# A graph attention layer over 200,000 edges: all er runs fetched by seven gathers, and three waits of GpSimd per chunk

## The chip, the cores and the metric

One Trainium2 chip, of which the program uses one core. The time is device microseconds from the first to the last instruction of an execution. The engines are called as in the profile: PE (TensorE; PEld its weight loads), DVE (VectorE), ACT (ScalarE), POOL (GpSimd) and SP (SyncE, which here only issues DMAs).

## The reference, cut to what matters

```python
h = relu(layernorm(x))                                  # 12500 nodes x 64
h_edge = ((h[src] + edge_attr) @ W)                     # 200000 edges, 2 heads x 64
s = leaky_relu(sum(h_edge * attn_l) + er[dst], 0.2)     # er = sum((h @ W) * attn_r), 2 per node
alpha = softmax of s over the edges with the same dst
ft = segment_sum(h_edge * alpha, dst).mean(heads)       # 12500 x 64
out = x + relu(batchnorm(ft) * gamma + beta)
```

The edges are sorted by dst, so 256 edges in a row (a group) touch few nodes, and these lie in a window of 32 nodes that begins at the group's first dst, its base. src is random: each edge's row of h must be gathered.

## The kernel before, in words

The 200,000 edges are cut into 49 chunks (NCH) of 16 groups (CG) of 256 edges, so a chunk has 32 tiles of 128 edges. Three things are made first: h for all nodes, the table h_tab in HBM (64 values of h and two scores per node), and er_tab in HBM (the two er values of each node, flat). Chunks 0 and 1 gather from x instead, since h_tab isn't ready then. Batch norm and the store follow the last chunk. All engines run through the chunks in program order and meet by semaphores alone:

- **POOL** issues one indirect DMA per tile (L576), 32 per chunk, into one of two buffers; `gather` waits for `e_ok` of two chunks earlier. Between tiles `keep_step` puts further waits in: from chunk 6 (LEAD) on `keep_step_late` waits ahead of tile 1 for the turned p of the chunk before last (`p_turned`), ahead of tile 9 for that chunk's sums (`sums_made`), ahead of tile 17 for their adding (`sums_added`), and ahead of tile 25 for the copied scores of the chunk before (`scores_ok`). Chunks 3 to 5 have waits of their own, at tiles 4, 12, 20 and 28; they are the same in both kernels.
- **SP** loads for each chunk the turned edge attributes (`load_bond`, 1 MB, L438), the er runs (`load_own`, L474) and two layouts of dst (`load_dst`, 544 KB, L444 and L447). `load_own(c)` reads 16 base values into registers and issues 16 DMAs of 256 bytes, each the er values of one group's window, into one of 16 partitions of `er_run`. Its order is dst of chunk c, bond of c+1, runs of c+1; dst waits for `er_added`, bond for the buffer's readers.
- **PE**, in chunk c: `far_scores` (L845) ends the row scores; four `turn`s (L811) transpose edge attributes of chunk c+1; `own_turn(c+1)` (L829, 16 small matmuls) turns er runs from 16 rows to 32 window places per group; L889 spreads a factor; L892 turns p, 2 matmuls (`p_turned`); 64 matmuls of L908 form the sums (`sums_made`, after 32 and after 64); then `bond_scores(c+1)` (L820) and `near_scores(c+1)` (L837).
- **ACT** copies the row scores (L699, `scores_ok`) and makes p (L709).
- **DVE** finds the maxima in the rows of scores, makes `scaled` (L1288, waits for `p_turned`), `er_st` and the one-hot of `make_near` (L1152 and L1154, wait for `own_turned`), adds edge attributes to gathered rows (`make_e`, L1008 and L1011, `e_ok`) and adds the sums to `acc` (L1316).

`scores_made` is what L845 signals and what L699 waits for; `scores_ok` is what L699 signals. In `er_st` each er value is put where its group is, and PE multiplies it by the one-hot of dst in L837.

## Time and profile before

| | us |
|---|---|
| median of 3 runs | 2362.96 (2358.36 to 2365.01) |
| the profiled execution | 2351.55 |
| its span, first to last instruction | 2349.8 |
| POOL busy | 1485.7 |
| DVE busy | 1052.5 |
| PE busy | 988.9 |
| ACT busy | 118.4 |

The profiled execution is 11.4 us below the median of the runs. Of its time 1.75 us lie outside the span. An engine's busy time counts instructions only, not the time between them. In the views, "idle before" a group is the time its engine did nothing just ahead of it, and the name behind the arrow is what ended that time; "issue" means that nothing which the profile shows was waited for, "remote" that the releaser isn't among the instructions it could match.

### The profile page before, as it was taken

The page shows a single profiled execution, that of the slowest core. Times are in us where ns is not written, and L with a number is a line of the kernel's source. Part 1 is how long each engine was busy: PE and PEld are TensorE (multiplying, and loading weights), DVE is VectorE, ACT ScalarE, POOL GpSimd, SP SyncE. Part 2 cuts the span into 40 slices and gives each one's busy share as a digit, 9 for nine tenths or more (in the row PEclk, how much of TensorE's full clock was granted, in tenths as well). Part 3 has the DMA queues.
Part 4 walks back from the last instruction along what each step waited for, and adds up shares of the span by engine and source line. Part 5 has one row for each costly group of instructions (what it writes and reads, how often), then busy time and mean ns, then how long its engine had stood idle before and what let it go on. Part 6 is the DMA issues. An engine that isn't in the chain of part 4 may idle for free.

```text
span 2349.8 us, 22337 instructions
## 1 busy us (share of the span) xinstructions
PE 988.9 (42%) x6924; PEld 716.2 (30%) x6924; DVE 1052.5 (45%) x3131; ACT 118.4 (5%) x243; POOL 1485.7 (63%) x1573
## 2 busy tenths in 40 slices
PE   1614463343244335434433433454344335434446
PEld 1503242232232233323322322333233223323335
DVE  5744373443354344434533443444345344434447
ACT  1420000000000000000000000000000000000002
POOL 7466556666666666666666666666666666666660
PEclk9856676676677666656766766666567666665767
DMA  6222232222223222322222232223222222222224
GB/s 177 73 50 51 55 95 52 51 68 64 51 51 80 53 51 51 80 52 51 79 53 50 52 80 52 50 51 79 51 51 79 53 50 51 80 52 51 60 53 111
DMA packets 72398, 149.35 MB, mean 64 GB/s; under 512 B 29854, under 2 KB 32712, under 8 KB 65752
## 3 DMA queue, kind: packets, MB, share of 16 engines
q0 software_dynamic: 50016, 52.85, 14.5%
q1 hardware_dynamic: 21146, 91.29, 11.0%
q10 hardware_dynamic: 1112, 3.73, 0.6%
q8 instruction: 56, 0.92, 0.2%
q14 instruction: 68, 0.56, 0.1%
HBM read 141.16 MB, written 6.60 MB: 63 GB/s over the span
## 4 chain that ended last, share of the span: by engine, by line
issue 44%; PE 23%; another core or an unknown queue 23%; DVE 5%; ACT 1%; DVEq 0%; ACTq 0%
PE po L908 8%; PE p_s L820 6%; PE pt L811 3%; PE p_s L837 2%; PE p_q L762 1%; PE p_s L845 1%; DVE acc L1316 1%; PE p_m L892 1%; PE p_q L769 0%; PE p_m L829 0%; DVE work L1011 0%; ACT pT L709 0%; PE p_m L889 0%; DVE ohT_i L1152 0%
## 5 line engine op out<-in xcount | busy, mean ns | idle before, releaser
L576 POOL DMA_INDIRECT work<-h_tab,srcI x1499 | 1423.4, 950 | 770.7 <-issue 427.6
L908 PE MATMUL po<-scaled,work 128*65 128x64 f32 x3104 | 315.4, 284 | 585.4 <-issue 576.6
L908 PEld LDWEIGHTS po<-scaled,work 128*65 128x65 f32 x3104 | 298.4, 200 | 646.8 <-issue 645.5
L1288 DVE TENSOR_TENSOR scaled<-onehot,p_m 128x2048 f32<-128x2048 f32 x48 | 109.8, 2287 | 767.1 <-remote 766.6
L811 PE MATMUL pt<-ident,work 128*128 128x128 f32 x784 | 180.5, 334 | 308.5 <-issue 304.5
L1316 DVE TENSOR_TENSOR acc<-acc,po 65x64 f32 x776 | 168.8, 217 | 220.4 <-remote 168.5
L820 PE MATMUL p_s<-work,wpair 128*32 128x256 f32 x784 | 226.9, 443 | 41.7 <-issue 41.2
L811 PEld LDWEIGHTS pt<-ident,work 128*128 128x128 f32 x784 | 116.2, 175 | 321.1 <-issue 313.3
L1011 DVE TENSOR_TENSOR work<-work,pt 128x512 f32<-128x512 f32 x196 | 133.1, 679 | 72.4 <-issue 38.3
L820 PEld LDWEIGHTS p_s<-work,wpair 128*32 128x32 f32 x784 | 95.1, 126 | 168.7 <-issue 120.6
L699 ACT ACTIVATE s_raw<-p_s 32x256 f32<-32x256 f32 x49 | 18.3, 374 | 1836.2 <-issue 676.6
L837 PE MATMUL p_s<-ohT_i,er_st 128*32 128x256 f32 x392 | 97.8, 394 | 26.3 <-DVE er_st L1154 22.5
L762 PE MATMUL p_q<-wz,acc 65*125 65x65 f32 x376 | 63.6, 324 | 74.1 <-issue 65.8
L762 PEld LDWEIGHTS p_q<-wz,acc 65*125 65x125 f32 x376 | 58.2, 234 | 83.0 <-issue 83.0
L576 POOL DMA_INDIRECT work<-in_x,srcI x64 | 61.3, 957 | 34.3 <-issue 18.6
L892 PE MATMUL p_m<-ident,pT 32*128 32x32 f32 x98 | 21.0, 266 | 143.0 <-issue 133.6
L1152 DVE TENSOR_TENSOR ohT_i<-ohT_i,p_m 128x1024 f32<-128x1024 int32 x49 | 59.5, 1214 | 20.6 <-remote 20.6
L1235 DVE SCALAR_TENSOR_TENSOR p_r<-s_raw 32x256 f32<-32x256 f32 x49 | 20.6, 421 | 102.6 <-issue 66.4
L837 PEld LDWEIGHTS p_s<-ohT_i,er_st 128*32 128x32 f32 x392 | 44.2, 113 | 71.3 <-DVE er_st L1154 22.6
L1145 DVE TENSOR_TENSOR onehot<-p_m,rel_i 128x1024 f32<-128x1024 f32 x49 | 59.6, 1216 | 0.0
L892 PEld LDWEIGHTS p_m<-ident,pT 32*128 32x128 f32 x98 | 15.2, 190 | 130.6 <-issue 120.9
L829 PE MATMUL p_m<-ident,er_run 16*32 16x4 f32 x784 | 19.0, 188 | 72.8 <-issue 41.5
(189 smaller groups left out, 930.0 us busy)
## 6 DMA issues: line engine op xcount, KB each, us to landing
work<-in_ea_t SPq DMA_DIRECT2D x49, 1024.0 KB
ohT_i<-in_dst_n SPq DMA_DIRECT2D x49, 512.0 KB
work<-h_tab,srcI POOLq DMA_INDIRECT x1499
er_run<-er_tab SPq DMA_DIRECT2D x784, 0.2 KB
h_tab<-acc SPq DMA_DIRECT2D x1, 2887.5 KB
work<-in_x SPq DMA_DIRECT2D x1, 2800.0 KB
out<-work SPq DMA_DIRECT2D x5, 448.0 KB
acc<-in_x ACTq DMA_DIRECT2D x3, 672.0 KB
```

The source lines that it names most:

```text
L576: pool.indirect_dma_start(out=row, out_offset=None, in_=x if c < RAW else h_tab, in_offset=bass.IndirectOffsetOnAxis(ap=srcI[:, c, j, g:g ...
L762: m = mm(z_bank(b)[0:NP_, c0:c0 + F1], view(acc[0:F1, hd, 0:1], [[NR, NP_]], b * ZBL + r), wz[:, hd, :], start=True, stop=True)
L811: m = nc.tensor.transpose(pt[n % 2][:, (j * 2 + i) * P:(j * 2 + i + 1) * P], bt[c % 2][:, 2 * k + i, j * P:(j + 1) * P], ident[:, :])
L820: m = mm(sT_ps, wpair[:, i, :, :].rearrange("p h g -> p (h g)"), bt[c % 2][:, i, :], start=(i == 0), stop=False, skip_group_check=True)
L837: m = mm(sT_ps, er_st[:, b, :, :].rearrange("p h g -> p (h g)"), ohT[:, b, :], start=False, stop=False, skip_group_check=True)
L892: m = nc.tensor.transpose(p_e[:, :, j, :], pT[:, j * P:(j + 1) * P], ident[0:R2, 0:R2])
L908: m = mm(bank[0:F1, w0:w0 + H * WIN], edge[c % 2][:, j, g, :], scaled[:, j * CG + g, :, :].rearrange("p h w -> p (h w)"), start=(j == 0), ...
L1011: v.tensor_tensor(edge[q][:, :, GQ * k:GQ * (k + 1), 0:F], part_h[:, :, :, 0:F], pt[k % 2][:, :].rearrange("p (j g f) -> p j g f", j=EPP, ...
L1145: step(v.tensor_tensor(onehot[:, :, :], view(iota, [[0, CT], [1, WIN]]), view(rel[:, c], [[1, CT], [0, WIN]]), ALU.is_equal))
L1152: also(v.tensor_tensor(ohT, ohT_i[:, :, :], view(tgt[:, c * NB4:(c + 1) * NB4], [[1, NB4], [0, GROUP]]), ALU.is_equal))
L1288: v.tensor_tensor(scaled[:, :, :, :], view(onehot[:, :, :], [[WIN, CT], [0, H], [1, WIN]]), view(p_m[:, 0:H * CT], [[1, CT], [CT, H], [0, ...
L1316: added = v.tensor_tensor(at, at, bank[0:F1, w0:w0 + H * WIN].rearrange("p (h w) -> p h w", h=H), ALU.add)
```

## The change

SP no longer fetches er runs. All of them come at once, before the chunks: after the gathers of chunk 1, POOL waits for er_tab and issues seven indirect DMAs, each of up to 128 rows of 256 bytes, one row per group (784 in all), at offsets that the host gives in `base_o`. PE turns them all once in `own_turn`, 56 matmuls into one PSUM bank, DVE copies them once into `er_all` in SBUF, and `make_near` reads its `er_st` from there. The per-chunk `own_turn`, the 784 small DMAs with their register reads, the DVE step that scaled the offsets, and the waits on `own_in`, `offs_ok` and, per chunk, `own_turned` are gone. In `keep_step_late` the four waits become three: `p_turned` stays at tile 1, `sums_made` moves from tile 9 to tile 12, `sums_added` goes, and `scores_ok` at tile 25 becomes `scores_made` at tile 23.

```diff
@@ -14,6 +14,7 @@
 RAW = 2
 LEAD = 6
 CHUNK = CG * GROUP
+OC = P // CG
 NCH = -(-E // CHUNK)
 NGR = -(-E // GROUP)
 NGP = NCH * CG
...
@@ -25,6 +26,8 @@
 assert FULL + 1 == NGR
 FH = F + H
 NB4 = 4
+NOG = -(-NCH // OC)
+OWC = H * OC * NB4
 EPAD = NGP * GROUP
 NACC = N + WIN
 NP_, NB = 125, 100
...
@@ -93,11 +96,12 @@
         srcI = sb("srcI", [P, NCH, EPP, CG], i32)
         rel_i = sb("rel_i", [P, NCH, EPP, CG], i32)
         rel = rel_i[:, :, :, :].bitcast(f32)
-        er_run = sb("er_run", [CG, 2, WIN, H])
+        er_run = sb("er_run", [P, NOG, WIN, H])
+        er_idx = sb("er_idx", [P, NOG], i32)
+        er_all = sb("er_all", [P, NOG * OWC])
         er_st = sb("er_st", [P, NB4, H, CG])
         own = sb("own", [P, NB4, CG])
         elh = sb("elh", [P, 2, EPP, H, CG])
-        offs = sb("offs", [P, CG], i32)
         raw_mv = sb("raw_mv", [P, 2, EPP, CG])
         ident = sb("ident", [P, P])
         ones = sb("ones", [P, P])
...
@@ -225,7 +229,6 @@
         tgt = p_m[:, 128:128 + NCH * NB4]
         iota = p_m[:, 512 - WIN:512]
         sL = p_r[0:R2, 0:GROUP]
-        own_ps = p_m[:, 336:336 + H * NB4].rearrange("p (h b) -> p h b", h=H)
         odd_ps = p_r[:, 0:1]
         ln_m, ln_r = p_r[:, 0:NB], p_r[:, NB:2 * NB]
         wb_ps = p_q[:, 0:H * F]
...
@@ -454,7 +448,7 @@
                              bass.AP(base_q.tensor, a * NCH * NB4, [[0, WIN], [1, NCH * NB4]])).then_inc(base_in, 16)
             sp.dma_start(rel_i[:, :], dst_l[:, :]).then_inc(dst_in, 16)
             load_dst(0)
-            sp.dma_start(offs[0:NCH, 0:CG], base_l.rearrange("(c g) -> c g", g=CG)).then_inc(offs_in, 16)
+            sp.dma_start(er_idx[:, :], base_o).then_inc(er_idx_in, 16)
             load_bond(1)
 
             sp.wait_ge(er_ok, 1)
...
@@ -466,21 +460,9 @@
             for p0, p1 in zip(PS, PS[1:]):
                 sp.dma_start(h_tab.rearrange("(p b) f -> p b f", b=NB)[p0:p1], hrow[p0:p1]).then_inc(htab_in, 16)
 
-            def load_own(c):
-
-                if c >= 2:
-                    sp.wait_ge(own_turned, c - 1)
-                for g, n0 in enumerate(far_regs(c, 0, CG, N * H * 4, ENG.SP)):
-                    sp.dma_start(er_run[g:g + 1, c % 2, :, :].rearrange("o n h -> o (n h)").bitcast(u8),
-                                 er_bytes[bass.ds(n0, WIN * H * 4)].rearrange("(o n) -> o n", o=1)).then_inc(own_in[c % 2], 16)
-
-            sp.wait_ge(ertab_in, 48)
-            sp.wait_ge(offs_ok, 1)
-            load_own(0)
             for c in range(1, NCH):
                 if c >= 2:
                     load_bond(c)
-                load_own(c)
                 load_dst(c)
 
             sp.wait_ge(sums_made, 2 * (NCH - 1))
...
@@ -559,12 +541,10 @@
 
                 if at == 1:
                     pool.wait_ge(p_turned, c - 1)
-                elif at == 9:
+                elif at == 12:
                     pool.wait_ge(sums_made, 2 * (c - 1))
-                elif at == 17:
-                    pool.wait_ge(sums_added, 2 * (c - 1))
-                elif at == 25:
-                    pool.wait_ge(scores_ok, c)
+                elif at == 23:
+                    pool.wait_ge(scores_made, c)
 
             def gather(c, k):
                 q = c % 2
...
@@ -582,6 +562,14 @@
                 gather(0, k)
             for k in range(NQ):
                 gather(1, k)
+            pool.wait_ge(er_idx_in, 16)
+            pool.wait_ge(ertab_in, 48)
+            er_runs = er_tab.rearrange("(n o) -> n o", o=1)
+            for q in range(NOG):
+                n = min(P, NGP - q * P)
+                pool.indirect_dma_start(out=er_run[0:n, q].rearrange("p n h -> p (n h)"), out_offset=None, in_=er_runs,
+                                        in_offset=bass.IndirectOffsetOnAxis(ap=er_idx[0:n, q:q + 1], axis=0)
+                                        ).then_inc(own_in, 16)
             pool.wait_ge(src_in, 16)
             pool.wait_ge(htab_in, 32)
             for c in range(RAW, NCH):
...
@@ -821,13 +808,16 @@
                            start=(i == 0), stop=False, skip_group_check=True)
                 m.then_inc(bond_scored, 1)
 
-            def own_turn(c):
-
-                pe.wait_ge(own_in[c % 2], 16 * CG * (c // 2 + 1))
-                for a in range(CG // NB4):
-                    for hd in range(H):
-                        m = mm(own_ps[a * WIN:(a + 1) * WIN, hd, :], er_run[:, c % 2, :, hd], ident[0:CG, a * NB4:(a + 1) * NB4],
-                               start=True, stop=True)
+            def own_turn():
+
+                pe.wait_ge(own_in, 16 * NOG)
+                for q in range(NOG):
+                    n, cs = min(P, NGP - q * P), min(OC, NCH - q * OC)
+                    for a in range(CG // NB4):
+                        for hd in range(H):
+                            c0 = q * OWC + hd * OC * NB4
+                            m = mm(po[0][a * WIN:(a + 1) * WIN, c0:c0 + cs * NB4], er_run[0:n, q, :, hd],
+                                   view(ident[0:n, :], [[CG, cs], [1, NB4]], a * NB4), start=True, stop=True)
                 m.then_inc(own_turned, 1)
 
             def near_scores(c):
...
@@ -858,7 +848,7 @@
 
             for k in range(NQ):
                 turn(1, k)
-            own_turn(0)
+            own_turn()
             near_scores(0)
 
             def chunk(c):
...
@@ -884,8 +874,6 @@
                 if RAW <= c + 1 < NCH:
                     turn(c + 1, 1)
                 pe.wait_ge(open_exp, c + 1)
-                if c + 1 < NCH:
-                    own_turn(c + 1)
                 mm(fb_ps, ones[0:1, 0:F1], fexp[:, :], start=True, stop=True).then_inc(open_all, 1)
                 pe.wait_ge(p_ok, c + 1)
                 for j in range(EPP):
...
@@ -1147,16 +1135,12 @@
 
             def make_near(c):
 
-                dve.wait_ge(own_turned, c + 1)
                 dve.wait_ge(near_in, 16 * (c + 1))
                 also(v.tensor_tensor(ohT, ohT_i[:, :, :], view(tgt[:, c * NB4:(c + 1) * NB4], [[1, NB4], [0, GROUP]]),
                                      ALU.is_equal))
-                v.tensor_tensor(er_st[:, :, :, :], view(own_ps, [[1, NB4], [NB4, H], [0, CG]]),
+                v.tensor_tensor(er_st[:, :, :, :], view(er_all[:, :], [[1, NB4], [OC * NB4, H], [0, CG]], c // OC * OWC + c % OC * NB4),
                                 view(own[:, :, :], [[CG, NB4], [0, H], [1, CG]]), ALU.mult).then_inc(near_ok, 1)
 
-            dve.wait_ge(offs_in, 16)
-            step(v.tensor_scalar(offs[0:NCH, 0:CG], offs[0:NCH, 0:CG], float(N), float(H * 4), ALU.min, ALU.mult))
-            signal(offs_ok)
             dve.wait_ge(odd_sum, 1)
             step(v.tensor_scalar(flag_n[:, 0:1], odd_ps[BP:BP + 1], 0.0, None, ALU.is_gt))
 
...
@@ -1179,6 +1163,11 @@
             scored(1)
             for k in range(NQ):
                 make_e(1, k)
+            dve.wait_ge(own_turned, 1)
+            whole = NCH // OC
+            step(v.tensor_copy(er_all[:, 0:whole * OWC], po[0][:, 0:whole * OWC]))
+            step(v.tensor_copy(view(er_all[:, :], [[OC * NB4, H], [1, NCH % OC * NB4]], whole * OWC),
+                               view(po[0][:, :], [[OC * NB4, H], [1, NCH % OC * NB4]], whole * OWC)))
             make_near(0)
             dve.wait_ge(ident_ok, 1)
             step(v.tensor_tensor(fold[:, 0, :].rearrange("p (r f) -> p r f", r=NR), view(ident[:, :], [[0, NR], [1, F]]),
...
@@ -1467,6 +1456,9 @@
                               for g in range(c * CG, (c + 1) * CG)]).reshape(NCH, H * CG, GROUP + 2)
     lay["base_l"] = dst_p[1:1 + EPAD:GROUP]
     lay["base_q"] = dst_p[1:1 + EPAD:GROUP].reshape(NCH, CG // NB4, NB4).transpose(1, 0, 2)
+    base_p = _np.full(NOG * P, N, _np.int32)
+    base_p[:NGP] = lay["base_l"]
+    lay["base_o"] = base_p.reshape(NOG, P).T * H
     lay["ea_t"] = ea_p.reshape(NCH, CG // 2, 2, GROUP, F).transpose(0, 2, 4, 1, 3).reshape(NCH, P, CG // 2, GROUP)
 
     nc = _bacc.Bacc("TRN2", target_bir_lowering=False, num_devices=1)
```

## Rows read from the trace of the kernel before

**Rows 1.** the page: length of the span, busy time and count of each engine
```profile
span 2349.8 us, 22337 instructions
PE 988.9 (42%) x6924; PEld 716.2 (30%) x6924; DVE 1052.5 (45%) x3131; ACT 118.4 (5%) x243; POOL 1485.7 (63%) x1573
```

**Rows 2.** waits of POOL, 330 to 2290 us: us in total, times, longest
```profile
POOL work L576 <- issue: 389.8, 1279, 0.3
POOL work L576 <- remote: 225.2, 62, 4.7
POOL work L576 <- PE po L908: 49.6, 23, 2.3
```

**Rows 3.** windows, gathers of L576 alone: us, busy (count), clock, DMA share, GB/s
```profile
330.00:2290.00 1960.00, 1295.16 (x1365) 0.65 0.25 59
```

**Rows 4.** timeline of POOL, one chunk: start, us, tile [idle before, releaser]
```profile
1039.80 0.95 POOL L576 DMA_INDIRECT work<-h_tab,srcI  x1 [0.30 <-issue]
...
1059.12 0.95 POOL L576 DMA_INDIRECT work<-h_tab,srcI  x1 [4.63 <-remote]
...
1071.06 0.94 POOL L576 DMA_INDIRECT work<-h_tab,srcI  x1 [2.21 <-PE po L908]
```

**Rows 5.** timeline of PE, the same chunk
```profile
1045.22 0.21 PE L892 MATMUL p_m<-ident,pT 32*128 32x32 f32 x1 [2.59 <-issue]
...
1056.42 0.37 PE L811 MATMUL pt<-ident,work 128*128 128x128 f32 x1 [2.43 <-issue]
...
1061.28 6.68 PE L908 MATMUL po<-scaled,work 128*65 128x64 f32 x59 [4.49 <-issue]
...
1070.45 0.34 PE L908 MATMUL po<-scaled,work 128*65 128x64 f32 x1 [0.51 <-issue]
...
1077.89 0.60 PE L845 MATMUL p_s<-ident,elh 128*32 128x128 f32 x4
```

**Rows 6.** timeline of DVE, the same chunk
```profile
1039.05 0.37 DVE L1261 TENSOR_TENSOR mx<-scans 32x256 f32<-32x256 f32 x1
...
1058.89 2.29 DVE L1288 TENSOR_TENSOR scaled<-onehot,p_m 128x2048 f32<-128x2048 f32 x1 [14.35 <-remote]
```

**Rows 7.** timeline of SP, the same chunk
```profile
1034.21 0.44 SPq L438 DMA_DIRECT2D work<-in_ea_t  x1
1035.90 24.14 SPq L474 DMA_DIRECT2D er_run<-er_tab  x16
```

**Rows 8.** timelines of SP, PE, DVE and POOL, 247 to 292 us
```profile
247.30 9.13 SPq L474 DMA_DIRECT2D er_run<-er_tab  x16
...
265.86 0.60 PE L811 MATMUL pt<-ident,work 128*128 128x128 f32 x4
...
287.54 1.98 DVE L1316 TENSOR_TENSOR acc<-acc,po 65x64 f32 x8 [20.75 <-issue]
...
291.95 0.94 POOL L576 DMA_INDIRECT work<-h_tab,srcI  x1 [4.70 <-ACT s_raw L699]
```

**Rows 9.** timelines of POOL and PE, before the first er run is fetched
```profile
57.51 0.94 POOL L576 DMA_INDIRECT work<-in_x,srcI  x1 [0.30 <-issue]
...
59.83 1.85 PE L790 MATMUL p_s<-wlr,onehot 128*125 128x8 f32 x8 [15.67 <-issue]
```

**Rows 10.** timelines of POOL, SP, PE and DVE, 110 to 168 us
```profile
110.61 0.94 POOL L576 DMA_INDIRECT work<-h_tab,srcI  x1 [13.06 <-DMA h_tab<-acc]
...
111.84 31.12 SPq L474 DMA_DIRECT2D er_run<-er_tab  x32
...
139.80 0.41 PE L829 MATMUL p_m<-ident,er_run 16*32 16x4 f32 x16
...
161.22 1.22 DVE L1152 TENSOR_TENSOR ohT_i<-ohT_i,p_m 128x1024 f32<-128x1024 int32 x1 [20.63 <-remote]
...
167.36 1.00 POOL L576 DMA_INDIRECT work<-h_tab,srcI  x1 [12.04 <-ACT s_raw L699]
```

**Rows 11.** groups by line and form, DVE: busy us, mean ns, idle before
```profile
L1154 DVE TENSOR_TENSOR er_st<-p_m,own 128x128 f32<-128x128 f32 x49 | 13.9, 283 | 0.0
```

More of the change, by code:

```diff
@@ L53, in z_upto, with gnn_kernel @@
     return max(0, min(c - LAG + 1 + 2 * (c == NCH - 1), ZIN))
-def gnn_kernel(nc, x, src, dst, ea, w_l, gb_l, src_l, dst_l, dst_pad, dst_n, dst_r, base_l, base_q, ea_t, out):
+def gnn_kernel(nc, x, src, dst, ea, w_l, gb_l, src_l, dst_l, dst_pad, dst_n, dst_r, base_l, base_q, base_o, ea_t, out):
     f32, i32, u8 = mybir.dt.float32, mybir.dt.int32, mybir.dt.uint8
@@ L254, in gnn_kernel @@
         ertab_in = sem("ertab_in")
-        offs_in = sem("offs_in")
-        offs_ok = sem("offs_ok")
-        own_in = [sem(f"own_in{i}") for i in range(2)]
+        er_idx_in = sem("er_idx_in")
+        own_in = sem("own_in")
         own_turned = sem("own_turned")
@@ L374, in tiles_of @@
                     if (c * CG + g) * GROUP + j * P < E]
-        def far_regs(c, o0, o1, last, which):
-            return nc.values_load_multi_w_load_instructions(
-                offs[c:c + 1, o0:o1], engines=[which], min_val=0, max_val=last,
-                skip_runtime_bounds_check_because="src and dst hold numbers of nodes")[1]
-        er_bytes = er_tab.bitcast(u8)
         def gathers_upto(c, k):
@@ L723, in closing @@
                     z_keep(b, zT_made, zT_ok)
-            act.wait_ge(offs_ok, 1)
             for c in range(NCH - 1):
```

## The prediction

> **What bounds the kernel now.** I read the page first: no engine is busy for more than 63% of the span, and the busiest is POOL [rows 1]. So I asked for POOL's waits and for its gathers over the even part of the run, 330 to 2290 us. There 1365 gathers take 1295.2 us, 0.949 us each [rows 3]. Before 1279 of them POOL idles 0.30 us each, which is its own issue [rows 2]. A chunk of 32 gathers thus can't be faster than 32 x (0.949 + 0.305) = 40.1 us. The other 85 gathers come after real waits, 225.2 + 49.6 = 274.8 us in all [rows 2]; less 85 x 0.30 us of ordinary issue that is 249.3 us, and over 1365 / 32 = 42.7 chunks it is 5.84 us per chunk. 40.1 + 5.84 = 45.9 us is the beat of the kernel: POOL gathers all the time and stops twice per chunk. POOL sets the time, and only its stops can be saved.
>
> Where the stops are shows one chunk. POOL stops ahead of tile 1 for 4.63 us (from 1054.5 to 1059.1) and ahead of tile 9 for 2.21 us (1068.85 to 1071.06) [rows 4]; ahead of tiles 17 and 25 it doesn't. The first is the wait for the turned p. Yet PE had ended that transpose at 1045.4 [rows 5], while DVE, which needs the same signal, sat idle for 14.35 us and went on at 1058.9, 4.4 us after POOL had stopped [rows 6]. The work was long done; its signal was not seen. In the same stretch PE issues one matmul per 2.8 us (2.43 idle before a 0.37 one), and from 1061.3 on it does 59 in 6.7 us [rows 5]. So something holds back PE's instructions and signals while POOL gathers without a break, and lets go some 4 us after POOL stops. I call it the hold. The second stop is the same, younger: PE's last sum ends at 1070.8, POOL goes on at 1071.06 [rows 4, 5].
>
> Who causes the hold? Two readings. For SP's er runs: in this chunk the 1 MB load goes out at 1034.2, 16 small DMAs follow from 1035.9 on and take 24.1 us instead of a few [rows 7]; the hold begins in just these microseconds. Against it: SP's last DMA ended at 256.4, PE did its work up to 266.5 at speed, and still DVE waited 20.75 us for the second half of the sums, until 287.5; POOL had stopped at 287.25 [rows 8]. And before any er run was fetched PE stood 15.7 us and resumed at 59.8, after POOL had stopped at 58.5 [rows 9]. So POOL's gathers and PE's bursts are enough for a hold; the er runs may be what starts the one that ends at tile 1.
>
> **The change, part by part.**
>
> *784 small DMAs go.* SP's time is free: it isn't on POOL's beat. Their direct worth is 0. Their indirect worth is the hold of tile 1. If it no longer arises, p's signal arrives when PE ends L892, 9 us before POOL gets to tile 1 (1045.4 against 1054.5), and the stop of 4.63 us becomes 0 (0.3 of issue stays: 4.3 saved). If it arises later and is young when POOL stops, I take the young stop of rows 4, 2.21 us: 2.4 saved. If it arises as before: 0.
>
> *Per-chunk `own_turn` goes.* 16 matmuls that take 0.41 us [rows 10] on the way from the row scores to p. The path to p has 9 us of slack, so 0 on the beat. They are also a burst of 32 PE instructions in 0.4 us just when the hold of tile 1 begins.
>
> *`er_st` reads SBUF.* It took 283 ns from PSUM [rows 11]; as a DVE step it stays at that, under POOL's beat. Bounds: 0, and 49 x 0.28 = 14 us if it ever stood in POOL's way. The row for that is L1261, two SBUF inputs, 0.37 us from 1039.05 on: the gather behind it starts at 1039.80 after the usual 0.30 [rows 4, 6]. I take 0. The Trainium skill, "SBUF — State Buffer", section "Who interferes with whom", says that a DVE instruction with two SBUF inputs contends with a GpSimd instruction that reads SBUF, and `er_st` becomes one. By that the sum would be up to those 14 us higher; the row of this trace speaks against it.
>
> *The stop of the sums moves from tile 9 to tile 12.* The sums end at 1070.8 by PE, POOL would come to tile 12 at 1059.12 + 11 x 1.25 = 1072.9. Without a hold there would be no stop at all: 1.9 saved. But the 85 stops of rows 2 are two in each of 42.7 chunks, so the sums' signal is late every time, and if it is held POOL must stop whenever it comes, with a hold that is 3.75 us older. Bounds for this stop: 0 and 4.63 us, the oldest seen. If the hold of tile 1 is gone, `scaled` and the sums run while POOL still gathers the tiles before 1, so that the sums' hold is some 13 us old at tile 12; I take 3.1 us, between the young 2.21 and the old 4.63.
>
> *`sums_added` goes, `scores_made` at tile 23.* Neither tile 17 nor 25 stopped POOL, so the removal saves 0. L845 ends at 1078.5 [rows 5]; tile 23 comes at 1071.06 + 14 x 1.25 = 1088.6 in the old order, 10 us later. Even with all work behind the sums 3.75 us later, there are 6 us left. I take 0; if that signal is held too, it is a third stop of 1.9 to 4.3 us net.
>
> *Seven gathers more, at the start.* 7 x 1.25 = 8.8 us of POOL, behind chunk 1's gathers and ahead of chunk 2's. There POOL idled 13.06 us for h_tab [rows 10], and er_tab is stored before h_tab. So 0, at worst 8.8.
>
> *The first chunk starts earlier.* SP's first 32 er DMAs run from 111.8 to 143.0; L829 ends at 140.2, DVE sees it at 161.2 after 20.63 us of idling, and POOL stops 12.04 us for chunk 0's scores, until 167.4 [rows 10]. After the change `own_turned` is one early signal. If it is seen at once, POOL's stop goes: 12.04 - 0.30 = 11.7 saved. If it is held as L829's was: 0. I take 11.7.
>
> **Sum.** Chunks 6 to 48 are 43 chunks. Stops now: 5.84 net. Then: at tile 1 a mean of 0 and 1.9 (young, net of issue), 0.95; at tile 12 3.1 - 0.3 = 2.8; together 3.75. Saved 43 x 2.1 = 90 us. With the start: 90 + 12 = 102. 2351.6 - 102 = 2250 for a profiled execution; the median stands 11.4 us above it, so 2261. With the ends of the two stops (0 + 1.4, and 1.9 + 4.3) it is between 43 x 4.4 = 189 saved and 43 x 0.4 = 16 lost, so 2162 to 2367 with the start saved.
>
> **Rivals.**
>
> *A, the same beat.* The hold arises without er runs, as at 267 to 287 [rows 8], and the stops stay 4.6 and 2.2 us. Only the start is saved: 2363 - 12 = 2351, and 0.3 us per chunk either way makes it 2338 to 2364. For it: rows 8 and 9. Against it: the hold of tile 1 begins with the er runs. The Trainium skill, "DMA: Bandwidth & Descriptors", section "Issuing engines are not separate DMA queues", says that the engine which starts a DMA gives only its own issue time, usually small; by it, taking 784 issues from SP, which is idle anyway, changes nothing, which is this rival without the start: 2363.
>
> *B, no hold at all.* Without er runs both stops vanish: 43 x 5.84 = 251, with the start 2363 - 251 - 12 = 2100. Against it: rows 8 and 9.
>
> *C, slower: three stops.* The later pause lets the hold age, PE does `bond_scores` and the row scores late and in a hold of their own, and tile 23, where tile 25 never stopped, becomes a third stop. With the old two it costs 1.9 to 4.3 more per chunk: 43 x 1.9 = 82, less the start 12, gives 2433, at most 2536. It decides as soon as the stops' sum exceeds 5.84 + (12 + 7) / 43 = 6.3 us net per chunk.
>
> **How the numbers follow.** Within 0.3%, 7 us, a change can't be told from none. Chances: the forecast (the stop of tile 1 short or gone) 0.42; A 0.28; B 0.10; C 0.20. A is faster in half of its cases, the same in 0.09 and slower in 0.05 of the total. Faster: 0.42 + 0.10 + 0.14 = 0.66; same 0.09; slower 0.20 + 0.05 = 0.25. The forecast's own range is 2162 to 2367. The whole range leaves out most of B and the upper half of C, 0.09 + 0.10: 2110 to 2435. Both signs stand in it, since the trace doesn't tell what starts the hold.
>
> **What the profile after would show.** Right: L576's waits per chunk sum to about 3.8 us net, none or a 2 us one at tile 1, about 3 us at tile 12, none at tile 23; L1288's idle time far below the 14.35 us of rows 6; the first chunk's L1152 before 150 us. A would show 4.6 us at tile 1 and PE at one matmul per microsecond or slower before it. C would show three waits per chunk. The prediction is wrong if what starts the hold of tile 1 is the 1 MB load issued 1.7 us before the er runs, which I can't part from them in this trace.

## The result: 0.5% slower, and the profile after

The changed kernel takes 2372.22 us (median of 38 runs, 2359.23 to 2381.06), the kernel before 2360.04 us (38 runs, 2346.01 to 2369.48) on the same chips. The ratio is 1.0053, 95% interval 1.004 to 1.0066. The forecast was 2261 us; the direction was wrong. The two profiled executions took 2363.43 and 2351.55 us, each some 9 us below its median.

First the page (span, busy us and counts), which answers to [rows 1]:
```profile
span 2361.7 us, 19286 instructions
PE 991.9 (42%) x6252; PEld 697.5 (30%) x6252; DVE 1057.9 (45%) x3132; ACT 117.0 (5%) x243; POOL 1486.6 (63%) x1580
```
Then POOL's waits and its gathers in the even part, 330 to 2290 us, which answer to [rows 2, 3]:
```profile
POOL work L556 <- issue: 388.3, 1274, 0.3
POOL work L556 <- remote: 221.6, 75, 4.1
POOL work L556 <- PE po L896: 58.6, 10, 8.1
POOL work L556 <- PE p_m L880: 18.7, 1, 18.7
```
```profile
330.00:2290.00 1960.00, 1286.51 (x1360) 0.65 0.25 59
```
3051 instructions are gone and each engine's busy time is within 6 us of before's, the weight loads 19 us less. The beat is still POOL's: in this stretch it gathers 1360 tiles where it gathered 1365, at 0.946 us each. There are still two stops per chunk. What is new is the third line: ten stops for the sums of up to 8.1 us, where the longest was 2.3. The granted clock of this stretch is 0.65 in both kernels, so the clock is no rival here. The line of 18.7 us is tile 1 of chunk 6, the first stop of `keep_step_late`. It still belongs to the start; before has it too, ahead of the window:
```profile
325.20 0.94 POOL L576 DMA_INDIRECT work<-h_tab,srcI  x1 [15.50 <-PE p_m L892]
```
```profile
335.09 0.94 POOL L556 DMA_INDIRECT work<-h_tab,srcI  x1 [18.69 <-PE p_m L880]
```

The timeline of POOL over two chunks, its stops alone (start, us, tile [idle before, releaser]), answers to [rows 4]; the first and third lines are tile 1, the others tile 12:
```profile
746.67 0.94 POOL L556 DMA_INDIRECT work<-h_tab,srcI  x1 [3.90 <-remote]
...
762.27 0.94 POOL L556 DMA_INDIRECT work<-h_tab,srcI  x1 [2.13 <-remote]
...
789.37 0.94 POOL L556 DMA_INDIRECT work<-h_tab,srcI  x1 [1.00 <-remote]
...
810.95 0.94 POOL L556 DMA_INDIRECT work<-h_tab,srcI  x1 [8.11 <-PE po L896]
```
PE and DVE in the same two chunks answer to [rows 5, 6]:
```profile
748.83 5.33 PE L896 MATMUL po<-scaled,work 128*65 128x64 f32 x64 [17.68 <-issue]
...
774.03 0.42 PE L880 MATMUL p_m<-ident,pT 32*128 32x32 f32 x2 [2.03 <-issue]
...
791.53 3.53 PE L896 MATMUL po<-scaled,work 128*65 128x64 f32 x30 [16.04 <-issue]
796.12 0.27 PE L896 MATMUL po<-scaled,work 128*65 128x64 f32 x1 [1.07 <-issue]
799.62 0.26 PE L896 MATMUL po<-scaled,work 128*65 128x64 f32 x1 [3.23 <-issue]
...
807.32 3.35 PE L896 MATMUL po<-scaled,work 128*65 128x64 f32 x29 [1.13 <-issue]
```
```profile
746.44 2.29 DVE L1277 TENSOR_TENSOR scaled<-onehot,p_m 128x2048 f32<-128x2048 f32 x1 [16.50 <-remote]
...
789.14 2.29 DVE L1277 TENSOR_TENSOR scaled<-onehot,p_m 128x2048 f32<-128x2048 f32 x1 [14.85 <-remote]
```
The first chunk is the usual kind. POOL stops for 3.90 us, VectorE sees p at 746.44, and the 64 matmuls of the sums run in one piece, 5.33 us. The second chunk differs. P was turned by 774.45; its signal came at 789.14, when POOL had stood only 0.8 us, so the stop is 1.00. POOL gathers on, the burst starts at 791.53, and after 30 matmuls it crawls: one every 1.4 to 3.5 us. POOL stops at 802.84 for the sums, and PE is let go at 807.32, 4.5 us later. One short stop was paid for with 8.11 us. The pair costs 9.1 us instead of 6.0.

I sorted chunks 7 to 48, 42 of them, by their first stop, in each trace: "late" where p came only after 3.5 us of stop or more, "early" below that. Stops are means in us with the 0.30 of issue in them, first the one at tile 1, then the one for the sums. "Net" is all stops of chunks 6 to 48 less issue, per chunk; the long stop of chunk 6 is in it. Each line is one execution.

| profiled run | late: count (stops) | early: count (stops) | net | span |
|---|---|---|---|---|
| before | 42 (4.54, 1.96) | 0 | 6.15 | 2349.8 |
| changed | 32 (3.93, 2.16) | 10 (2.44, 5.86) | 6.35 | 2361.7 |

The 11.9 us between the two profiled spans are these. The gather of tile 1 in chunk 6 starts at 335.09 instead of 325.20: 9.9 come from the start. From there to the last gather's end it is 1967.4 instead of 1966.5: 0.9, namely 5.3 us more of stops, less 4.4 of shorter gathers. Behind the last gather it is 59.2 instead of 58.1: 1.1. In the even part the 32 late pairs cost 6.10 instead of 6.50 us, which gives 13 us back; the ten early pairs at 8.30 cost 18 more than before's. Had they cost 6.10 as well, 10 x 2.2 = 22 us less, the changed kernel would have been the faster in spite of its start.

One trace of each kernel says little of the start. Up to that gather the code is the changed kernel's in nine of the traces of this document, this one among them, where it comes at 331.8 to 338.2, and before's in four, where it comes at 321.2 to 333.3. The means are 334.3 and 327.0: the start is some 7 us longer, and a part of the 9.9 us may be chance.

The early chunks show how the two stops hang together. In the trace above and in the changed kernel's second one (further down) there are 24, and 60 late ones:

| first stop | chunks | matmuls of the sums before PE is held | second stop |
|---|---|---|---|
| 0.3 to 1.1 | 4 | 30 | 8.1 to 8.8 |
| 1.7 to 1.8 | 2 | 33 | 7.2 |
| 2.5 to 2.6 | 9 | 36 to 38 | 5.8 to 6.1 |
| 3.1 to 3.3 | 9 | 45 or 46 | 4.1 to 4.3 |
| 3.6 to 4.1 | 60 | all 64 | 2.1 to 2.2 |

The start, which was to save 11.7 us, answers to [rows 10]: timelines of POOL and PE.
```profile
100.59 0.94 POOL L570 DMA_INDIRECT er_run<-er_tab,er_idx  x1 [1.47 <-DMA er_tab<-acc]
...
113.31 0.96 POOL L556 DMA_INDIRECT work<-h_tab,srcI  x1 [4.38 <-issue]
...
172.51 1.00 POOL L556 DMA_INDIRECT work<-h_tab,srcI  x1 [14.56 <-ACT s_raw L687]
```
```profile
141.84 0.69 PE L819 MATMUL po<-ident,er_run 128*32 128x32 f32 x33
144.87 0.21 PE L819 MATMUL po<-ident,er_run 128*32 128x32 f32 x1 [2.34 <-issue]
...
163.77 1.41 PE L819 MATMUL po<-ident,er_run 128*32 128x32 f32 x69 [0.44 <-issue]
```
The wait for h_tab (13.06 before) has become 1.47, seven gathers, and 4.38: chunk 2 starts 2.7 us later. And the turn of all runs at once is itself a burst that is caught (its 56 calls stand in the trace as 112 matmuls, as the 32 calls of the sums stand as 64): 33 matmuls, then one per 2.8 us from 144.9 on, and free at 163.77, 5.8 us after POOL had stopped at 157.95. POOL's stop is 14.56 us instead of 12.04.

### The profile page after: what moved, and what is told of

The parts are those of the page before. It is cut to its first block, busy times and chain, and to the rows that moved or that the text cites. A ratio compares the mean times of both kernels' runs of the same rounds, so it can differ in the third digit from the quotient of the medians.

```text
span 2361.7 us, 19286 instructions
## 1 busy us (share of the span) xinstructions
PE 991.9 (42%) x6252; PEld 697.5 (30%) x6252; DVE 1057.9 (45%) x3132; ACT 117.0 (5%) x243; POOL 1486.6 (63%) x1580
## 4 chain that ended last, share of the span: by engine, by line
issue 34%; another core or an unknown queue 30%; DVE 23%; PE 11%; ACT 1%; DVEq 1%; ACTq 0%
DVE acc L1305 4%; PE po L896 4%; DVE work L999 3%; PE p_s L807 2%; DVE ohT_i L1139 1%; DVE onehot L1133 1%; PE pt L798 1%; DVE scans L1225 1%; PE p_s L827 1%; DVE scans L1226 1%; DVE scaled L1277 1%; DVE p_r L1224 1%; DVE mx L1251 1%; DVE mx L1252 1%
## 5 line engine op out<-in xcount | busy, mean ns | idle before, releaser
L807 PE MATMUL p_s<-work,wpair 128*32 128x256 f32 x784 | 267.0, 478 | 92.3 <-issue 88.2
L798 PE MATMUL pt<-ident,work 128*128 128x128 f32 x784 | 159.1, 331 | 55.0 <-issue 51.2
L798 PEld LDWEIGHTS pt<-ident,work 128*128 128x128 f32 x784 | 111.1, 174 | 54.2 <-issue 46.7
L749 PE MATMUL p_q<-wz,acc 65*125 65x65 f32 x376 | 54.1, 289 | 20.1 <-ACT acc L680 12.7
L877 PE MATMUL p_m<-fexp,ones 1*65 1x2 f32 x98 | 16.1, 231 | 104.8 <-issue 70.1
L749 PEld LDWEIGHTS p_q<-wz,acc 65*125 65x125 f32 x376 | 49.1, 201 | 29.3 <-issue 29.3
L877 PEld LDWEIGHTS p_m<-fexp,ones 1*65 1x65 f32 x98 | 11.9, 169 | 117.0 <-issue 77.9
```

What stands on the lines that cost most here:

```text
L749: m = mm(z_bank(b)[0:NP_, c0:c0 + F1], view(acc[0:F1, hd, 0:1], [[NR, NP_]], b * ZBL + r), wz[:, hd, :], start=True, stop=True)
L798: m = nc.tensor.transpose(pt[n % 2][:, (j * 2 + i) * P:(j * 2 + i + 1) * P], bt[c % 2][:, 2 * k + i, j * P:(j + 1) * P], ident[:, :])
L807: m = mm(sT_ps, wpair[:, i, :, :].rearrange("p h g -> p (h g)"), bt[c % 2][:, i, :], start=(i == 0), stop=False, skip_group_check=True)
```

## The experiments

Times are medians, ratios are to the kernel before, measured beside each. "Changed" means the kernel after the change. In the diffs line numbers are left out.

**The waits and the er runs, one by one.** First the changed kernel with the four waits of before:
```diff
-                elif at == 12:
+                elif at == 9:
                     pool.wait_ge(sums_made, 2 * (c - 1))
-                elif at == 23:
-                    pool.wait_ge(scores_made, c)
+                elif at == 17:
+                    pool.wait_ge(sums_added, 2 * (c - 1))
+                elif at == 25:
+                    pool.wait_ge(scores_ok, c)
```


> The changed kernel with the four waits of the kernel before (turned p at tile 1, sums at 9, added sums at 17, copied scores at 25). Theory M (the later wait lets the hold age): the second stop falls from about 3.0 us back to about 2.0 us per chunk, 43 x 1.0 = 43 us less than the changed kernel, and as the first stop stays near 3.6 us the time is about 2330 us, below the kernel before (some 20 to 40 us). Rival N (the sum of the two stops is what counts, one gives what the other takes): the first stop grows to about 4.5 us, the time stays within 10 us of the changed kernel.

Measured 2405.3 us (6 runs), ratio 1.0200 (1.0167 to 1.0234): 23 late chunks (4.23, 1.90), 19 early (1.25, 7.81), net 7.15. Neither theory came true: the time rose, with 19 short first stops that neither had foreseen.

Then the kernel before with the three waits (the same diff turned round):

> The kernel before with the three waits of the changed kernel (1, 12, 23), its per-chunk er runs kept. Theory M: the second stop grows by about 1 us, the time rises by about 40 us to 2400. Theory R (the three waits are harmless, the slower time comes from the start, where seven more gathers and a held own_turned shift everything): unchanged within 5 us. Theory G (the er runs cost something by themselves that the change did save): this run is slower than the changed kernel.

Measured 2359.94 us (12 runs), ratio 1.0028 (1.0008 to 1.0048): 42 late (4.08, 2.59), net 6.33. Against the trace of before the second stop grew by 0.6 us and the first gave 0.5 back, so most of what theory M charged for the later wait did not come. So the er runs' work out of the chunk alone (with the new start) costs 2.0%, the moved waits alone 0.3%, and both 0.5%: they don't add. It is the removal that makes early chunks (none without it). With the three waits there are fewer of them, 10 and 14 in two traces of the changed kernel against 19 in this one; which of the moved waits does that, no run parts.

**Is it the 1 MB load?** In one kernel it waits for p, in the next it is left out from chunk 2 on (the output then rests on old bond rows):
```diff
                 if c >= 2:
                     sp.wait_ge(bond_turned, NQ * (c - 1))
                     sp.wait_ge(bond_scored, c - 1)
+                    sp.wait_ge(p_turned, c - 1)
```
```diff
-                if c >= 2:
-                    load_bond(c)
                 load_dst(c)
...
```
PE's wait for the load is loosened to fit.

> The changed kernel with the 1 MB load issued only after the turned p of the chunk in work. Theory L (the 1 MB load starts the hold that ends at tile 1): p is then turned and seen in time, the stop at tile 1 falls from 3.6 us to nothing or 2 us in most chunks, the time falls by 40 to 130 us. Theory P (POOL's gathers and PE's bursts are enough): the hold comes anyway, the stop at tile 1 stays above 3 us, the time within 15 us of the changed kernel or higher.

> The changed kernel without the 1 MB loads of chunks 2 to 48 (PE turns and scores what lies in the buffers, so the edge attributes of chunks 0 and 1 stand for all others). Theory L: no hold at tile 1, its stop vanishes, about 3.6 us per chunk or 150 us less. Theory P: the stops stay within 1 us of the changed kernel's.

Measured 2392.77 us (4 runs), ratio 1.0176 (1.0138 to 1.0214), 25 late (3.89, 2.13) and 17 early (1.78, 6.88), net 6.82; and 2393.63 us (2 runs), ratio 1.0168 (1.0123 to 1.0213), 22 late (3.87, 2.13) and 20 early (1.98, 6.59), net 6.93. POOL's waits without the load:
```profile
POOL work L554 <- remote: 169.5, 63, 4.0
POOL work L554 <- PE po L894: 125.7, 19, 8.2
```
The hold is there with neither er runs nor 1 MB loads, so neither is needed for it. What SP still loads is dst, 544 KB per chunk, and that isn't needed either: in the same trace SP issues it at 723.9 to 724.7 and at 775.8 to 776.6, while PE, caught in its sums, starts one matmul every 2.1 to 2.8 us from 755.6 to 765.4. In 755 to 766 the gathers' 224 packets are all that moves by DMA. POOL's gathers beside PE's work are enough. That the load does it was my prediction's escape, and it falls too.

**Which part of the er runs kept p late?** The changed kernel, once with 16 DMAs of 256 bytes on SP per chunk that nobody reads (SP also waits, ahead of them, until those of the chunk before have landed), once with 16 tiny matmuls (8 calls) into an unread corner where `own_turn` was:
```diff
+                for g in range(CG):
+                    sp.dma_start(er_idle[g:g + 1, :], ...).then_inc(idle_in, 16)
```
```diff
+                        for hd in range(H):
+                            mm(p_m[a * WIN:(a + 1) * WIN, 336 + hd * NB4:336 + (hd + 1) * NB4], er_run[0:CG, 0, :, hd],
+                               ident[0:CG, a * NB4:(a + 1) * NB4], start=True, stop=True)
```


> The changed kernel with 16 DMAs of 256 bytes per chunk put back on SP at the old place; nobody reads them and their addresses are constants. Theory D (SP's small DMAs are what made the turned p reliably late in the kernel before, so that POOL's stop at tile 1 always lifted the hold right ahead of the burst of sums): all 42 later chunks again show a stop of 3.5 to 4.7 us at tile 1 and about 2.5 us at tile 12, none of the pairs with a short first and a 6 to 8 us second stop; the time falls to that of three_waits_alone, some 10 us below the changed kernel. Theory B (PE's burst of own_turn did it): pairs stay as in the changed kernel, 10 of 42 with a short first stop, the time within 5 us of it or above.

> The changed kernel with 16 tiny matmuls per chunk put back where own_turn was; nobody reads them. Theory B: all chunks show the late p again (3.5 to 4.7 us at tile 1, 2.5 at tile 12) and the time falls by some 10 us. Theory D: no change in the pairs, the time within 5 us of the changed kernel.

Measured 2350.88 us (12 runs), ratio 0.9965 (0.9942 to 0.9987), 41 late (3.99, 2.15), 1 early, net 5.91; and 2353.45 us (12 runs), ratio 0.9965 (0.9944 to 0.9986), 42 late (4.05, 2.14), net 5.97. Theories D and B each took one of the two to be the cause and the other to do nothing. Useless work added makes the kernel faster, and either kind is enough.

**P late by order.** ScalarE's copy of the scores, from which p is made, is held until the third quarter of the next chunk's rows has landed, in the kernel before and in the changed one:
```diff
                 act.wait_ge(scores_made, c + 1)
+                if LEAD <= c < NCH - 1:
+                    act.wait_ge(gat_in[(c + 1) % 2][2], 16 * gathers_upto(c + 1, 2))
```


> The kernel before, where ACT's copy of the row scores of chunk c also waits for tiles 16 to 23 of chunk c+1, some 8 us later than now. Theory A (a hold costs by its age when POOL stops: 2 us young, 4.5 us old): PE does the work behind the scores later, the hold that ends at tile 1 is younger and its stop falls from 4.6 to about 2 us, about 100 us less in all. Rival S (the stop at tile 1 costs the same whatever its age, or the hold begins with POOL and SP alone): stops unchanged, time within 10 us of before; or the chain gets too late and the stops grow.

> The changed kernel with the same delay of ACT's copy. Theory A: as there, the first stop near 2 us and the second near 2.2, 60 to 100 us less than the changed kernel. If what matters is only that p is never early, the pairs with a 6 to 8 us second stop vanish and the time falls by some 20 us. Rival S: no change within 10 us or slower.

Measured 2346.18 us (7 runs), ratio 0.9944 (0.9917 to 0.9970), 42 late (3.81, 1.72) and a stop of 1.0 at tile 25, net 5.93; and 2345.26 us (9 runs), ratio 0.9938 (0.9920 to 0.9957), 41 late (3.82, 2.14), 1 early, net 5.76. Theory A fell: the first stop went from 3.93 to 3.82 us in the changed kernel and from 4.54 to 3.81 in the kernel before, not to about 2. What came true is that the early pairs vanish; the one left is chunk 7, whose p is chunk 5's, and the delay begins with chunk 6. With late scores the kernel before is as fast as the changed one: it has no early pairs to lose, and gains by its shorter first stop.

**The control on one chip.** The runs with many early chunks and those with few had come from different chips, so the chip itself was a rival cause. Four kernels together on one chip:

> The changed kernel as it is, beside the next three on one chip. Theory that the er runs' small work kept p late: some of the 42 chunks from 7 on (10 in the first trace) have a first stop under 3.5 us and 4 to 8 us at tile 12, and the time is 0.8% or more above idle er DMAs and late scores of this call. Rival, that the chip decides it: this kernel has as few early chunks as those two here, and its time is within 0.3% of theirs.

> The kernel before as it is. Both theories: all 42 chunks with a late p, stops of 4 to 4.6 us at tile 1 and 1.7 to 2.0 at tile 9; it shows whether the first stop's length (4.55 in the first trace against 3.8 in the runs with late scores) belongs to the chip or to the kernel: if to the chip, it is here within 0.1 us of late scores' one.

> The changed kernel with 16 unread 256-byte DMAs of SP per chunk, again. Theory: 0 to 2 early chunks, net stops 0.4 us per chunk or more below the changed kernel of this call. Rival, the chip: as many early chunks as the changed kernel has here, and times within 0.3%.

> The changed kernel with ScalarE's copy of the scores held until the third quarter of the next rows has landed, again. Theory: 0 or 1 early chunks, ratio to before 0.992 to 0.997, under the changed kernel by 0.8% or more. Rival, the chip: within 0.3% of the changed kernel of this call.

| on one chip | us (runs) | ratio (95%) | profiled execution, us | late | early | net |
|---|---|---|---|---|---|---|
| changed | 2371.67 (8) | 1.0065 (1.0039 to 1.0090) | 2368.74 | 28 (3.91, 2.14) | 14 (2.42, 5.74) | 6.48 |
| before | 2355.70 (12) | 0.9998 (0.9977 to 1.0019) | 2338.81 | 42 (4.48, 1.75) | 0 | 5.90 |
| changed, idle er DMAs | 2347.12 (12) | 0.9966 (0.9945 to 0.9987) | 2345.86 | 42 (4.00, 2.15) | 0 | 5.90 |
| changed, late scores | 2348.44 (12) | 0.9963 (0.9943 to 0.9983) | 2342.73 | 40 (3.86, 2.15) | 2 | 5.79 |

POOL's waits of the changed kernel, and under them those with idle er DMAs:
```profile
POOL work L556 <- remote: 205.5, 71, 4.0
POOL work L556 <- PE po L896: 80.4, 14, 8.8
```
```profile
POOL work L565 <- remote: 260.6, 85, 4.2
POOL work L565 <- PE p_m L889: 18.9, 1, 18.9
```
The last line is chunk 6's. Fourteen long stops for the sums against none, on one chip, and 2371.67 against 2347.12 us: the chip is out. The sizes fit as well. The 14 early pairs cost 8.16 where late ones cost 6.05, 30 us in all; from tile 1 of chunk 6 to the last gather the changed kernel's trace takes 1974.1 us, the other two 1947.5 and 1946.1. The first stop of before is 4.48 here too, so its length belongs to the kernel. The net of before must not be set against the others: its profiled execution was the fastest of 12, 17 us below their median.

What holding p does is seen in the timeline of PE and DVE with late scores, ahead of a stop that begins at 787.5 and ends at 791.43:
```profile
784.36 0.42 PE L882 MATMUL p_m<-ident,pT 32*128 32x32 f32 x2 [1.93 <-ACT pT L699]
...
793.58 6.57 PE L898 MATMUL po<-scaled,work 128*65 128x64 f32 x64 [5.48 <-issue]
```
```profile
791.19 2.29 DVE L1279 TENSOR_TENSOR scaled<-onehot,p_m 128x2048 f32<-128x2048 f32 x1 [6.57 <-remote]
```
P is turned 2.7 us before POOL stops, and the stop is 3.95. In the changed kernel it is turned 9.7 to 14.0 us before, and a late stop is 3.6 to 4.1; in the kernel before 4.4 to 17.8 us before, with 4.3 to 4.7. So the stop hardly depends on how long p has been ready. But all 24 early signals of the two traces of the changed kernel came where p had waited 12.7 us or more at the stop, 14.0 to 17.0 us after the transpose. With 2.7 us there is no time for that. (Of the two early chunks with late scores one is chunk 7, with 2.54 and 5.93; the other has 3.18 and 2.21, with all 64 sums in one piece, so the length of the first stop isn't all that counts.) With the idle er DMAs p waits just as long, 12.7 to 14.0 us, and is never early; why the small work on SP or PE prevents it, no run shows.

**A longer first stop.** POOL waits at tile 1 for `scaled`, 2.3 us of VectorE's work behind p, with the scores as they are and with them late:
```diff
-                    pool.wait_ge(p_turned, c - 1)
+                    pool.wait_ge(scaled_ok, c - 1)
```


> The changed kernel, but ahead of tile 1 POOL waits until VectorE has scaled the rows with p (some 2.3 us of VectorE's work behind the turned p), so its first stop is longer by about that. Theory that a long stop clears PE for the whole burst of sums (free time grows with the stop): where p is seen early the first stop is 3.3 to 4.8 instead of 1.0 to 2.5 us, the 6 to 8 us stops at tile 12 are gone (2 us or less there), and the late chunks have 6.3 at tile 1 and 2 or less at tile 12; the sum is 5 to 8 net per chunk and lies between 2310 and 2400 us, by how often p is early; what decides the theory is that no chunk has a stop above 5 us at tile 12. Rival, that the late burst has to do with p's time alone and not with the length of the stop: chunks with an early p still show 6 us or more at tile 12, and the kernel is slower by 2.3 us per chunk, some 2460.

> The changed kernel with both: the wait ahead of tile 1 is for the scaled rows, and ScalarE's copy of the scores is held until the third quarter of the next rows has landed. With the scores late p is reliably late, so the first stop is 3.8 + 2.3, about 6.1 us. If free time grows with the stop, the stop at tile 12 falls from 2.1 towards nothing: sum 6.1, about as with late scores alone (2345 us, within 10). If it doesn't, the sum is 8.2 and the time about 2445.

Measured 2473.37 us (5 runs), ratio 1.0329 (1.0301 to 1.0357), all 42 chunks (6.35, 2.55), net 8.65; and 2480.09 us (5 runs), ratio 1.0367 (1.0344 to 1.0389), 42 (6.43, 2.54), net 8.72. POOL and PE of the former, one chunk:
```profile
777.99 0.94 POOL L556 DMA_INDIRECT work<-h_tab,srcI  x1 [6.53 <-DVE scaled L1277]
...
794.08 0.94 POOL L556 DMA_INDIRECT work<-h_tab,srcI  x1 [2.53 <-remote]
```
```profile
777.82 6.71 PE L896 MATMUL po<-scaled,work 128*65 128x64 f32 x64 [19.24 <-issue]
```
No chunk has over 2.6 us at tile 12, as the theory said; but the second stop did not shrink for the longer first one, as it also said. Behind a stop of 3.9 us the burst already ran whole, and 2.3 us more bought nothing. Below that the length of the stop does go with the share of the burst that runs (the table of early chunks), but no run here varied it there by order. Only three of these chunks had an early p (first stops of 4.0 to 5.7), so they barely tell whether length alone cures those; all three had 2.5 to 2.6 at tile 12.

**Where the sums are waited for.** With late scores at tile 9 instead of 12, first alone, then beside tile 12:

> The changed kernel with ScalarE's copy of the scores held until the third quarter of the next chunk's rows has landed (as in the run of the changed kernel with late scores), and with the wait for the sums ahead of tile 9 instead of tile 12. Theory that only the sum of the two stops counts and that the second one is how long the burst's last signal takes: stop at tile 9 of 1.7 to 2.0 instead of 2.1 us, first stop 3.8, so 0 to 0.4 us per chunk less than with tile 12, 2325 to 2345 us. Rival, that three tiles more of gathering before the wait are what gives the burst time: the stop at tile 9 grows by up to three gathers' time, 3.7 us, or chunks with 6 to 8 us there come back, as in the run with all four waits, and the time is 2370 or more.

> Late scores with the sums at tile 9, again, beside the same with tile 12. If only the sum of the two stops counts and no more is gained by waiting earlier: within 0.3% of the kernel of the next run. Rival, that the two waits closer together merge into one longer first stop (4.5 and 1.8 in the first trace, against 3.8 and 2.1): net 0.3 us per chunk more, 12 to 15 us slower than the next.

> The changed kernel with late scores (sums at tile 12), the partner of the run before: 3.8 and 2.1 us, 0.993 to 0.997 of before.

Measured 2360.96 us (5 runs), ratio 0.9865 (0.9841 to 0.9889), 41 late (4.48, 1.83), 1 early, net 6.11, beside a kernel before that took 2390.72 us; then side by side 2351.50 us (8 runs), 0.9951 (0.9931 to 0.9971), against 2343.84 us (6 runs), 0.9931 (0.9907 to 0.9955). Late stops 41 (4.27, 1.71) and 42 (3.85, 2.15), net 5.78 and 5.75: what tile 9 gives at the second stop it takes at the first. The two intervals overlap, so which is the better stays open. Why before was so slow beside the first one (2385.81 to 2400.14 us, on the chip on which it took 2355.70 another time), I don't know; 0.9865 isn't to be built on. The two kernels with the longer first stop were measured beside the same slow runs, so their ratios are too low for the same reason.

Last the changed kernel with the sums at tile 17, 6.2 us later:

> The changed kernel with the wait for the sums ahead of tile 17 instead of tile 12, which gives the burst 6.2 us more. Theory that a burst that the hold has caught is let go only by POOL's next stop: 5 to 18 early chunks of 42 still have 5 us or more at tile 17, late ones 2.1 to 2.6, and the time is 2365 to 2400. Rival, that the burst only wants time: in the early chunks the stop falls by 5 us or more, to 2 us or less, and the time is 2340 or less.

Measured 2406.19 us (6 runs), ratio 1.0175 (1.0149 to 1.0201). POOL's stop at tile 17 in one chunk, and PE:
```profile
829.17 0.94 POOL L556 DMA_INDIRECT work<-h_tab,srcI  x1 [7.11 <-PE po L896]
```
```profile
795.50 4.19 PE L896 MATMUL po<-scaled,work 128*65 128x64 f32 x36 [1.38 <-issue]
801.20 0.22 PE L896 MATMUL po<-scaled,work 128*65 128x64 f32 x1 [1.51 <-issue]
...
825.70 0.37 PE L896 MATMUL po<-scaled,work 128*65 128x64 f32 x1 [0.43 <-issue]
...
827.11 1.79 PE L896 MATMUL po<-scaled,work 128*65 128x64 f32 x14 [0.34 <-issue]
```
Of the 42 chunks 21 had no stop at tile 1 at all, and 6.4 to 7.9 us at tile 17; the others 2.7 to 3.3 and 2.8 to 3.9. The theory was right on the caught bursts and wrong on the rest: more chunks were caught than the 5 to 18 expected, none was late, and the time passed its 2400 us. More time doesn't help a caught burst: 28 matmuls were left at 801, and the last 14 left only at 827.1, 5.0 us after POOL had stopped at 822.06. This is the surest sign that it is POOL's stop that lets PE go.

## Why the prediction was wrong

The mechanism that was read from [rows 4, 5, 6] holds: POOL alone sets the beat, and its stops are not the time of the work but the time until what is held is let go. I called the second stop "the same" as the first; it needn't be. In rows 5 the last sum ends 0.3 us before POOL goes on, so there POOL waited for held matmuls (23 of the 85 stops in [rows 2] end so); at 762.27 above, 8 us after the last sum, for a held signal. The rest, step by step:

- **The step that failed** is "784 small DMAs go": that without er runs the hold of tile 1 would be gone or young. That stop was put at 0.95 us net per chunk; it measured 3.63 in 32 chunks and 2.14 in ten, with the long second stop behind. Both stops together were to be 3.75 us net and are 6.02 over chunks 7 to 48, so of the 90 us to be saved there none came. The runs without 1 MB loads and er runs show the hold with neither. [Rows 8] had said so, and I gave them 0.28. The er runs did the opposite of what I charged them with: they kept p late, and a late p is the cheaper one.
- **The sign** comes from what no rival had: a stop that is too short. Rival A (the same beat) had the mechanism, since late pairs cost 6.10 instead of 6.50, but not the early pairs at 8.30. C said that the change loses once the stops exceed 6.3 net. They didn't: the 6.35 of my table has chunk 6's long stop in it, which the 5.84 leaves out; by chunks 7 to 48 it is 6.02, where before has 5.90. The kernel is slower with shorter stops than C asked for because the start lost time instead of saving 12. C's third stop didn't come: tile 23 never stopped POOL in this window. That zero was right.
- **The sums at tile 12**: 2.8 net forecast; 1.86 in late chunks, 5.56 in early ones, 2.74 over all 42: right on average, by luck, since no chunk was near it. "Older hold, longer stop" is right in direction (1.71 at tile 9, 2.15 at tile 12), and the first stop pays it back.
- **The start**: 11.7 us saved was forecast, with the bound 0 "if it is held as L829's was". It was held, and POOL's stop grew by 2.5 us. The seven gathers, taken as hidden, did not hide: chunk 2 started 2.7 us later. By tile 1 of chunk 6 the trace was 9.9 us behind (some 7 by the means of all traces) instead of 12 ahead. How these add up between chunk 2 and chunk 6 no run parts.
- **`er_st` from SBUF** at 0 was right: L1141 takes 284 ns, where L1154 took 283 [rows 11], and the gathers take 0.946 us where they took 0.949. The Trainium skill's rule ("SBUF — State Buffer", "Who interferes with whom"), by which the prediction allowed up to 14 us, costs nothing that can be seen here.
- **SP's issues**: by the Trainium skill, "DMA: Bandwidth & Descriptors", "Issuing engines are not separate DMA queues", which has the issuing engine matter for its own, usually small, issue time alone, the prediction had 2363; 2372 came. Adding such idle DMAs to the changed kernel moved it from 2371.67 to 2347.12 us on one chip. Their own price is nothing that shows; with the change in when signals are seen they are worth 1%.

That the early pairs cost the even part its gain is shown by three separate cures (idle DMAs, idle matmuls, late scores), the first and the last beside the uncured kernel on one chip. The cured kernels have the same late start and are still 0.3 to 0.7% faster than before. Why p's signal comes early once the small work is gone stays open. The fastest version is the changed kernel with late scores: 0.9931 to 0.9963 of before, measured three times, and 23 us under the change as made on one chip. But the kernel before with late scores has 0.9944, in the same range: that the change itself is worth anything, no run shows.

## What to carry to other kernels

When an engine stops for work that was done long ago, the stop is the release time of a signal, and nothing is gained by making that work earlier; count how many stops there are and what each release lets through. Look at what the next burst needs before wishing a stop shorter: here 3 us saved at one cost 6 at the next. And repeat the unchanged kernels on the chip of the experiment before a difference between two measurements is called a cause.

## What the hardware showed that I had not expected

- PE is caught again some 6 to 8 us after POOL resumes in the two chunks shown: at 795 to 796 after 789.37 with a 1.00 us stop, at 754.8 after 746.67 with a 3.90 us stop. The 64 sums need 5.3 us from 2.2 us after the resumption, so they just fit after the long stop and not after the short one.
- The first stop of late chunks is 3.9 us after 21 gathers in a row (waits at tiles 12 and 1) and 4.3 to 4.5 after 24 (tiles 9 and 1); the second is 1.7 to 2.0 after 8 and 2.15 to 2.6 after 11. It looks as if a stop grew with the gathers since the last one. But the kernel before with late scores stops for 1.0 us at tile 25 and eight gathers later still for 3.81 at tile 1, so that rule isn't shown. Where no chunk or hardly any was early, the sum was 5.75 to 6.33 net wherever the waits stood (tile 9 or 12).
- Held, PE starts a matmul of the sums every 0.7 to 3.5 us, mostly after a whole multiple of 0.70 us: so it is for 104 of the 116 spacings over 0.5 us in the changed kernel's trace (796.12 and 799.62 above are five of them apart, 825.70 and 827.11 in the last experiment two).
- A caught burst comes free behind POOL's next stop: 4.5, 5.0 and 5.8 us after it begins in the three places shown, even 22 us into the hold, and 1.8 to 5.2 us in the 24 early chunks of the changed kernel's two traces.
